# Two of 23 expert tiles summed into the token rows on TensorE instead of by scatter-add

## The diff under test

ON_CHIP = 2: the results of tiles 21 and 22 no longer go to `ys` but, in a high and a low part, to SBUF (`ys_parts`, in the odd half of `parts13`). VectorE builds for each of the two tiles a 128x1024 matrix of ones and zeros that says which token a slot belongs to. TensorE multiplies them into four PSUM banks, two row tiles each. In moe(0) TensorE adds the rows loaded from `sum_dram` by a product with the identity, and ScalarE copies the sums to `x`; in moe(1) the rows come from `out_dram`, VectorE adds the banks to them, and SyncE stores them back pair by pair. The reload waits for the 21st scatter-add. In moe(0) ScalarE's decays come earlier and its and VectorE's parts of the value weights later, four weight loads move ahead of the large ones, and SPINS[3] goes from 58 to 32. Cut from the diff: tile places, semaphore names, and VectorE's `weight_lows`, whose four pieces become functions of their own with the same operations.

```diff
@@ -35,6 +35,9 @@
 RI = 1024
 IC = RI // P
 HALF = 512
+ON_CHIP = 2
+SC = NS - ON_CHIP
+X_BANK = (4, 5, 2, 3)
 SCALE = float(1.0 / np.sqrt(HD))
 EPS, EPS_RWKV = 1e-5, 1e-12
 BIG = 1e30
@@ -48,7 +51,7 @@
 SOFT = NT * REP
 
 
-SPINS = (9, 18, 20, 58, 40, 12)
+SPINS = (9, 18, 20, 32, 40, 12)
 
 
 def turns_before(i):
@@ -611,6 +619,11 @@
                     sp.wait_ge(S["ys_ready"], 7 + n)
                     sp.dma_start(rows[:, n, :], a["L0_attn_" + name].rearrange("(a d) -> a d", a=1)
                                  .broadcast_to([P, D])).then_inc(S["rows_in"], 16)
+                sp.wait_ge(S["ys_ready"], 13)
+                sp.dma_start(Wcr[:], chunks("L0_attn_Wcr")).then_inc(S["small_in"], 16)
+                for n, (tile, src) in enumerate(((Wv, "L0_attn_Wv"), (Wr, "L0_attn_Wr"), (Wo, "L0_attn_Wo"))):
+                    sp.wait_ge(S["ys_ready"], 14 + n)
+                    sp.dma_start(tile[:], chunks(src)).then_inc(S["small_in"], 16)
                 ck_dram, cv_dram = chunks("L0_attn_Wck"), chunks("L0_attn_Wcv")
                 for c in range(DC):
                     sp.wait_ge(S["ys_ready"], 2 * T // P + 1 + c)
@@ -619,10 +632,6 @@
                     half = slice(n * IC // 2, (n + 1) * IC // 2)
                     sp.wait_ge(S["ys_ready"], 2 * T // P + 3 + n)
                     sp.dma_start(Wcv[:, half], cv_dram[:, half]).then_inc(S["cv_in"], 16)
-                sp.wait_ge(S["ys_ready"], 2 * T // P + 5)
-                sp.dma_start(Wcr[:], chunks("L0_attn_Wcr")).then_inc(S["small_in"], 16)
-                for tile, src in ((Wv, "L0_attn_Wv"), (Wr, "L0_attn_Wr"), (Wo, "L0_attn_Wo")):
-                    sp.dma_start(tile[:], chunks(src)).then_inc(S["small_in"], 16)
 
             def moe(f):
 
@@ -639,18 +648,27 @@
                 if f == 0:
                     mixing_weights()
 
+            def load_sums(f):
+
+                sp.wait_ge(S["added"], 16 * SC * (f + 1))
+                for n in range(NT // 2):
+                    pair = slice(2 * n, 2 * n + 2)
+                    sp.dma_start(x[:, pair, :], sum_tiles[f][:, pair, :]).then_inc(pair_in[n], 16)
+
             attention_weights(0)
             moe(0)
-            sp.wait_ge(S["added"], 16 * NS)
+            load_sums(0)
+            attention_weights(1)
+            moe(1)
+            load_sums(1)
             for n in range(NT // 2):
                 pair = slice(2 * n, 2 * n + 2)
-                sp.dma_start(x[:, pair, :], sum_tiles[0][:, pair, :]).then_inc(pair_in[n], 16)
-            attention_weights(1)
-            moe(1)
+                sp.wait_ge(S["x_ready"], NT // 2 + n + 1)
+                sp.dma_start(sum_tiles[1][:, pair, :], x[:, pair, :]).then_inc(S["stored"], 16)
+            sp.wait_ge(S["stored"], 16 * NT // 2)
             sp.wait_ge(S["saved"], 16)
             sp.wait_ge(S["spare_in"], 16 * 2)
             sp.wait_ge(S["halves_in"], 16 * NT * 2)
-            sp.wait_ge(S["added"], 16 * NS * 2)
 
 
         @block.gpsimd
@@ -763,8 +781,8 @@
             def scatter(f, tau):
 
                 pool.wait_ge(S["ys_ready"], NS * f + tau + 1)
-                if NS * f + tau:
-                    pool.wait_ge(S["added"], 16 * (NS * f + tau))
+                if SC * f + tau:
+                    pool.wait_ge(S["added"], 16 * (SC * f + tau))
                 pool.indirect_dma_start(
                     out=sums[f], out_offset=bass.IndirectOffsetOnAxis(ap=row_of[:, tau:tau + 1], axis=0),
                     in_=ys[:, tau % 2, :], in_offset=None, compute_op=ALU.add).then_inc(S["added"], 16)
@@ -775,14 +793,13 @@
                 gather(f, 0)
                 gather(f, 1)
                 pool.wait_ge(S["row_ready"], f + 1)
-                for tau in range(NS):
+                for tau in range(SC + 1):
                     if tau + 2 < NS:
                         gather(f, tau + 2)
                     if tau == 1:
                         pool.wait_ge(S["halves_in"], 16 * NT * (f + 1))
                     if tau:
                         scatter(f, tau - 1)
-                scatter(f, NS - 1)
 
             def rwkv():
 
@@ -909,8 +926,12 @@
             def take_ys(f, tau):
                 par = tau % 2
                 act.wait_ge(S["down_done"], NS * f + tau + 1)
+                if tau >= SC:
+                    act.activation(ys_parts[:, tau - SC, 0, :], ps[:, 7, 0:D], ACT.Copy, scale=slot_wts[:, tau:tau + 1]
+                                   ).then_inc(S["ys_ready"], 1)
+                    return
                 if tau >= 2:
-                    act.wait_ge(S["added"], 16 * (NS * f + tau - 1))
+                    act.wait_ge(S["added"], 16 * (SC * f + tau - 1))
                 else:
                     act.wait_ge(S["slot_wts_ready"], f + 1)
                 act.activation(ys[:, par, :], ps[:, 7, 0:D], ACT.Copy, scale=slot_wts[:, tau:tau + 1]).then_inc(S["ys_ready"], 1)
@@ -945,8 +966,14 @@
                 take_xs(f, 1)
                 for tau in range(NS):
                     silu(f, tau)
-                    if f == 0 and tau == NS - 1:
-                        split_cv(0)
+                    if tau == NS - 1:
+                        if f == 0:
+                            decays(0, 1)
+                        take_ys(f, tau - 1)
+                        take_hid(f, tau)
+                        if f == 0:
+                            decays(1, 6)
+                        continue
                     if 0 < tau < NS - 1:
                         take_xs(f, tau + 1)
                     if tau + 2 < NS:
@@ -962,8 +989,6 @@
                     if f == 0 and tau == NS - 2:
                         for c in range(DC):
                             split_ck(c)
-                    if f == 0 and tau == NS - 1:
-                        split_cv(1)
                 take_ys(f, NS - 1)
 
             def split_ck(c):
@@ -974,6 +999,13 @@
                 half = slice(n * IC // 2, (n + 1) * IC // 2)
                 act.wait_ge(S["cv_in"], 16 * 2)
                 act.activation(cv_high[:, half], Wcv[:, half], ACT.Copy).then_inc(S["wk_high"], 1)
+
+            def decays(first_t, last_t):
+
+                act.wait_ge(S["rows_in"], 16 * 6)
+                for t in range(first_t, last_t):
+                    act.activation(decT[:, t, :], rows[:, 5, :], ACT.Exp, scale=small[:, C_LEFT + t:C_LEFT + t + 1]
+                                   ).then_inc(S["dec_done"], 1)
 
             def deviations(level, half, k=1):
 
@@ -1050,17 +1082,20 @@
                 act.activation(rg[:, n % 4, 0:D], ps[:, n % 4, 0:D], ACT.Sigmoid).then_inc(S["cr_sig"], 1)
 
             def rwkv():
+                decays(6, NT)
                 act.wait_ge(S["small_in"], 16 * 4)
                 act.activation(cr_high[:], Wcr[:], ACT.Copy).then_inc(S["wk_high"], 1)
+                for n in range(NT // 2):
+                    act.wait_ge(S["x_sum"], n + 1)
+                    act.activation(x[:, 2 * n:2 * n + 2, :].rearrange("p t d -> p (t d)"), ps[:, X_BANK[n], :], ACT.Copy
+                                   ).then_inc(S["x_ready"], 1)
                 act.wait_ge(S["xT_edge"], 1)
                 act.activation(xT_high[:, :, 0:1], xT[:, :, 0:1], ACT.Copy).then_inc(S["xT_high"], 1)
-                act.wait_ge(S["rows_in"], 16 * 6)
-                for t in range(NT):
-                    act.activation(decT[:, t, :], rows[:, 5, :], ACT.Exp, scale=small[:, C_LEFT + t:C_LEFT + t + 1]
-                                   ).then_inc(S["dec_done"], 1)
                 deviations(OUTER, 0, 2)
                 outer(0)
                 deviations(FIRST_NORM, 0)
+                for n in range(2):
+                    split_cv(n)
                 deviations(OUTER, 1, 2)
                 first_norm(0)
                 take(0)
@@ -1345,6 +1380,31 @@
                         out=xsT[:, par, 1, c, :], in0=ps[:, 4 + par, c * P:(c + 1) * P], scalar=cols[:, c, N2:N2 + 1],
                         in1=xsT[:, par, 0, c, :].bitcast(F32), op0=ALU.mult, op1=ALU.subtract).then_inc(S["xsT_ready"], 1)
 
+            def one_hots(f):
+
+                link(dve.tensor_tensor(source[:, 1, SC:], source[:, 0, SC:], source[:, 2, SC:], ALU.add))
+                link(dve.tensor_scalar(source[:, 1, SC:], source[:, 1, SC:], 1.0 / P, None, ALU.mult))
+                dve.wait_ge(S["up_done"], NS * f + NS - 1)
+                for k in range(ON_CHIP):
+                    for t in range(NT):
+                        last = dve.tensor_scalar(onehot[:, k, t * P:(t + 1) * P], place16[:], source[:, 1, SC + k:SC + k + 1], float(t),
+                                                 ALU.add, ALU.is_equal)
+                    last.then_inc(S["onehot_ready"], 1)
+
+            def ys_low(f, tau):
+                dve.wait_ge(S["ys_ready"], NS * f + tau + 1)
+                dve.scalar_tensor_tensor(
+                    out=ys_parts[:, tau - SC, 1, :], in0=ps[:, 7, 0:D], scalar=slot_wts[:, tau:tau + 1],
```

(80 more changed lines are left out.)

## What the kernel has to compute

```python
x = x + 0.5 * ffn(layernorm(x))     # L0_ffn, 1024 tokens x 256 features, float32
x = x + attn(layernorm(x))          # L0_attn, an RWKV-like mixing layer with its own norms
x = x + 0.5 * ffn(layernorm(x))

def ffn(hidden):
    h = hidden + attention(rmsnorm(hidden, norm1_w), wq, wk, wv, wo)   # 16 heads, 4 kv heads, causal
    return h + moe(rmsnorm(h, norm2_w), gate_w, w1, w3, w2)

def moe(x, gate_w, w1, w3, w2):     # 8 experts, 512 hidden, the best 2 for each token
    w = softmax weights of the two chosen experts, 0 elsewhere
    out = 0
    for e in range(8):
        out = out + w[:, e:e+1] * ((silu(x @ w1[e]) * (x @ w3[e])) @ w2[e])
    return out

def attn(x):
    xln = ln(ln(x));  xs = shift(xln);  mix = xln * time_first + xs * (1 - time_first)
    v, r = xln @ Wv, sigmoid(mix @ Wr)
    dec = exp(time_decay * (T - 1 - t));  vmix = sum over t of v * dec
    x2 = x + r * (vmix @ Wo + bo)
    xc = ln(ln(x2));  kc = square(relu(shift(xc) @ Wck))
    return x2 + sigmoid(xc @ Wcr) * (kc @ Wcv)
```

## Baseline

| | |
|---|---|
| median of 3 (lowest, highest) | 1232.24 (1229.89, 1233.14) |
| profiled execution, its span | 1231.96, 1230.2 |
| mean granted TensorE clock | 0.988 |
| PE, DVE, ACT, POOL busy | 95%, 75%, 65%, 50% of the span |
| chain that ended last | PE 85%, DVE 6%, ACT 3%, DMA 2%, issue 2% |
| scatter-adds to `sum_dram` on that chain | 1% of the span, those to `out_dram` 1% |
| product of a 128x512 float32r operand (L1640 to L1642) | one each 0.23 |
| decays times rows, L1868, 32 passes of 128x256 float32 | 6.91 |
| spin products L1621 after the decay sums | 58 in 12.68 |

### Profiler output for the unedited kernel

How to read it: one execution, slowest core, us unless ns; L and a number is a source line. 1 busy time by engine, 2 the same in 40 slices (tenths; PEclk the granted TensorE clock), 3 DMA queues, 4 the chain that set the end, 5 groups by cost and what they waited for, 6 DMA issues and landing times.

```text
span 1230.2 us, 19010 instructions
## 1 busy us (share of the span) xinstructions
PE 1164.1 (95%) x6636; PEld 976.0 (79%) x6636; DVE 924.9 (75%) x1966; ACT 795.6 (65%) x1557; POOL 610.8 (50%) x453
## 2 busy tenths in 40 slices
PE   4899999999999899997998899999999999999995
PEld 3788888888888678884687688888888888858884
DVE  6777887887887777766787777787787788687772
ACT  5666676666666467775565766676666666557773
POOL 3666666666671235541001395775775763125552
PEclk9999999999999999999999999999999999989999
DMA  5100100100023643353101000000010011663332
GB/s 182 39 1 1 40 1 1 39 1 1 2 65 109 204 137 64 66 116 81 57 1 42 32 1 1 12 28 1 7 34 2 1 52 18 220 201 55 51 51 33
DMA packets 49070, 63.05 MB, mean 51 GB/s; under 512 B 5856, under 2 KB 36192, under 8 KB 48800
## 3 DMA queue, kind: packets, MB, share of 16 engines
q1 hardware_dynamic: 35728, 45.58, 11.2%
q0 software_dynamic: 11136, 14.16, 7.7%
q10 hardware_dynamic: 2112, 2.10, 0.5%
HBM read 50.55 MB, written 12.58 MB: 51 GB/s over the span
## 4 chain that ended last, share of the span: by engine, by line
PE 85%; DVE 6%; ACT 3%; DMA 2%; issue 2%; POOL 1%; POOLq 0%; SPq 0%; DVEq 0%; ACTq 0%
PE ps L1640 21%; PE ps L1642 21%; PE ps L1641 20%; PE ps L1710 10%; PE ps L1805 6%; PE ps L1621 2%; PE ps L1791 2%; DMA sum_dram<-ys,row_of 1%; PE ps L1762 1%; ACT probs L839 1%; DMA out_dram<-ys,row_of 1%; DVE stats L1391 1%; DVE h L1236 1%; PE ps L1868 1%; PE ps L1739 1%
## 5 line engine op out<-in xcount | busy, mean ns | idle before, releaser
L839 ACT ACTIVATE probs<-ps,negmax 128x128 f32<-128x128 f32 (+7 forms) x256 | 189.6, 741 | 89.0 <-DVE negmax L1214 85.7
L845 ACT ACTIVATE probsT<-ps 128x512 fp32r<-128x512 f32 x288 | 170.2, 597 | 112.1 <-PE ps L1710 110.7
L1220 DVE TENSOR_TENSOR probsT<-ps,probsT 128x512 fp32r<-128x512 f32 x288 | 195.8, 685 | 46.3 <-ACT probsT L845 44.2
L1214 DVE CUSTOM_DVE_ANT_0 ps<-ps,causal 128x128 f32<-128x128 f32 (+7 forms) x256 | 193.2, 761 | 28.8 <-PE ps L1642 26.7
L692 POOL TENSOR_TENSOR crossed<-crossed,rope 128x512 f32<-128x512 f32 x70 | 90.5, 1292 | 192.9 <-ACT crossed L825 192.9
L1710 PE MATMUL ps<-square,probs 128*128 128x128 f32 x1152 | 171.0, 273 | 5.7 <-ACT probs L839 5.3
L1710 PEld LDWEIGHTS ps<-square,probs 128*128 128x128 f32 x1152 | 141.0, 140 | 35.0 <-issue 4.2
L1337 DVE TENSOR_TENSOR parts<-experts,parts 128x1024 fp32r<-128x1024 f32 x92 | 112.2, 1225 | 56.8 <-ACT parts L889 56.8
L1236 DVE SCALAR_TENSOR_TENSOR h<-ps,rowinv,h 128x256 f32<-128x256 f32 x256 | 123.3, 482 | 35.8 <-PE ps L1642 27.2
L1640 PE MATMUL ps<-keysT,queriesT 128*128 128x512 f32 (+4 forms) x384 | 142.1, 370 | 3.1 <-DVE straight L1190 1.4
L1641 PE MATMUL ps<-keysT,queriesT 128*128 128x512 f32 (+4 forms) x384 | 131.1, 341 | 0.0
(11 more groups left out here) (264 smaller groups left out, 2848.4 us busy)
## 6 DMA issues: line engine op xcount, KB each, us to landing
experts<-in_L_ffn_w_dram SPq DMA_DIRECT2D x48, 512.0 KB, 7.0
w_in<-in_L_ffn_wq_dram SPq DMA_DIRECT2D x8, 512.0 KB, 3.9
wo_in<-in_L_ffn_wo_dram SPq DMA_DIRECT2D x8, 512.0 KB, 5.7
rows_dram<-probs ACTq DMA_DIRECT2D x4, 512.0 KB, 3.1
probs<-in_L_attn_x_dram SPq DMA_DIRECT2D x2, 512.0 KB, 4.5
w_in<-in_L_ffn_wk_dram SPq DMA_DIRECT2D x8, 128.0 KB, 4.7
straight<-in_L_ffn_wv_dram SPq DMA_DIRECT2D x2, 512.0 KB, 6.3
rope<-in_c_rope_dram SPq DMA_DIRECT2D x1, 1024.0 KB, 5.3
```

Of the source, the lines that this page charges most:

```text
L839: act.activation(probs[:, i % 2, k, 0:w], ps[:, 2 * slot_n:2 * slot_n + 2, :].rearrange("p b n -> p (b n)")[:, at:at + w], ACT.Exp, bias=n ...
L845: act.activation(probsT[:, m % 3, 0, :], ps[:, 4 + m % 2, :], ACT.Copy).then_inc(S["probsT_high"], 1)
L1214: dve.tensor_tensor_reduce(out=row, in0=row, in1=causal[:, T - w:T], scale=-1.0, scalar=LARGEST, op0=ALU.add, op1=ALU.min, accum_out=negma ...
L1220: dve.tensor_tensor(probsT[:, m % 3, 1, :], ps[:, 4 + m % 2, :], probsT[:, m % 3, 0, :].bitcast(F32), ALU.subtract).then_inc(S["probsT_low ...
```

## Forecast, written ahead of the run

The prediction took the serial chain of scatter-adds, not any compute engine, to bound both ends of the expert phase. 1232.2 - 5.4 (first phase) + 1.2 (end) = 1228.0, stated as 1227.8; range 1223.5 to 1231.5.

## On the chip

New time over old: 0.9915, so faster.

| | before | after |
|---|---|---|
| median of 8 | 1232.01 | 1221.41 |
| lowest, highest | 1229.89, 1234.88 | 1218.04, 1226.45 |
| profiled execution, its span | 1231.96, 1230.2 | 1219.8, 1217.9 |
| mean granted TensorE clock of that execution | 0.988 | 0.997 |

The ratio after/before is 0.9915 (95% interval 0.990 to 0.993), 10.6 us faster by the medians. The forecast was 1227.8, with a range from 1223.5 to 1231.5: the direction was right, but the 4.4 us forecast are less than half of the 10.6 measured.

What follows compares the result with a forecast made beforehand.

Steps and rivals of the forecast that it cites:

- The chain of scatter-adds as the limit: Around both ends of the expert phase: serial scatter-adds set the time; without two links the first pair is ready 6.8 us earlier.
- The new path behind ScalarE's last result: End of first phase: low part about 0.5, products about 1.4, copy 0.6; first pair ready near 563.6.
- What ScalarE takes back: After the first phase: ScalarE loads the square root's table (1.28) only after the fourth copy; VectorE waits some 1.3.
- First phase in all: End of first phase: 6.8 us earlier, less VectorE's wait of some 1.3, booked as 5.4 gained.
- The losses feared on the other side: Both phases: last first-phase result 2 later, last gatings 1 later, final stores 2 later than booked; time 1234.
- The end of the kernel: End of second phase: last store goes out 2.0 later than the last scatter, lands in 3.0 instead of 3.8; 1.2 lost.

## Afterwards

### Why the prediction was right in direction and wrong in size

- **The chain of scatter-adds as the limit (right).** The forecast was that neither compute nor the reload sets the time behind the expert tiles, but the scatter-adds, one after another. After the change rwkv's first statistics start at 562.98 instead of 570.43. Of these 7.45, 1.21 were there at tile 21 already (counted from 0; tile 22 is the last) and 6.24 belong to the change; forecast 6.8. The new path behind ScalarE's last result took 3.00 (559.98 to 562.98). The forecast's terms for it, a low part of 0.5, products of 1.4 and a copy of 0.6, add up to 2.5 and so to 563.3; it said 563.6, which is 2.84. The last result itself came 0.43 later than before, measured from tile 21 (9.16 against 8.73).
- **What ScalarE takes back (right).** The forecast booked 1.3 because the square root's table could no longer be loaded during the wait. VectorE stood 1.58 for ScalarE's first deviation, whose table load ran from 567.00 to 568.28; before the change it stood 0.27 there, so 1.31 were taken back. The Trainium skill's page "ScalarE: Activation LUTs", section "What ACT_TABLE_LOAD costs", gives about 1283 ns for the load, and by that the trace agrees (1.28). It adds a drain of about 1380 ns for each switch to a different set of functions, which this trace does not show: the load started 0.02 after ScalarE's instruction before it, and the deviation 0.01 after the load ended. The measurement decides.
- **First phase in all (right).** Forecast 5.4 gained. The earlier decays and the fewer spin products cannot be what gave it: before the change ScalarE already stood idle for 7.13 ahead of its first deviation, and nothing up to the point measured here waits for a spin product of TensorE. In the timelines the same ScalarE instruction of rwkv moved by 4.92 against tile 21, and by 4.91 or 4.92 in each of the six traces that have this part of the change. Another 0.67 came between tile 20 and tile 21 (0.4 to 0.7 in the six traces); its cause was not settled. With the second phase put back to 23 scatter-adds, the kernel took 1226.8, 4.8 less than the kernel before beside it (1231.57). With only the four weight loads moved earlier and all scatter-adds kept, the statistics came 1.34 earlier against tile 21 and the kernel no sooner (1231.59).
- **The losses feared on the other side (small).** The forecast's way to a slower kernel was that the last result of the first phase comes 2 later, the one-hots delay the last gating (VectorE's product with ScalarE's `gated` values) by 1 in both phases, and the final stores land 2 later than booked. Measured were 0.43 for the last result, no delay of the gating by the one-hots (VectorE still waited 0.24 and 0.26 for ScalarE there), and stores that landed sooner than booked.
- **The end of the kernel (wrong, the failed step).** The forecast booked 1.2 lost: the last store would go out 2.0 later than the last scatter-add did and land in 3.0 instead of 3.8. What followed the landing before, 4.7 us with nothing in them (1221.70 + 3.8 to 1230.2), was tacitly kept as if it closed any program. The first half held: the last store went out 4.0 after ScalarE's last result (1214.8 - 1210.8; forecast 4.1) and landed in about 2.4. The second half did not: only about 0.7 followed that landing, so 3.50 were gained, since 7.1 instead of 10.6 pass from the last result to the end. The long end belongs to GpSimd, not to the landing or to SyncE's wait for it. After its last instruction the program needs 6.3 to 6.9 more to end: 6.9 before the change (1223.26 to 1230.2), 6.8 with the second phase put back, 6.8 with one late scatter-add added to the changed kernel, 6.3 with one late multiplication of 0.61, which moves no data by DMA. That last one made the stretch from VectorE's last addition to the end 7.0 instead of 3.1; the same multiplication started 7.4 before the last addition's end left it at 3.2. What GpSimd does in that time no trace shows. In the changed kernel GpSimd's last instruction ends at 1205.26, 12.6 ahead of the end, so there is room for its close beside the last tiles. Mis-sized: a loss of 1.2 was a gain of 3.50, which makes 4.7 of the miss of 6.4 between 1227.8 and 1221.4.
- **The clock (missing in the sum).** The gains at the two ends make 9.1 (0.67 + 4.92 + 3.50); the medians differ by 10.6, and by 13.35 when the changed kernel was run again (1219.0 against 1232.35). The rest went with TensorE's granted clock, which the forecast did not book at all. Executions of the changed kernel fall into groups: near 1218 to 1220 with means of 0.995 to 0.999 (7 of 12), near 1223 with 0.991 to 0.993, near 1226.4 with 0.987 or 0.988. The kernel before had 0.982 to 0.992 in 36 executions. Part of that is only in the mean: in 560 to 570 the granted clock was 0.83 before, after TensorE had stood 5.79 for the decays, and in its 11.2 us of idle end 0.74; neither stretch delays anything in these two kernels by itself (the first transposes of rwkv started 0.70 behind ScalarE's start on their input before and 0.65 after). After the change the first is filled with placing products, and its clock was 1.00 in all six traces. The Trainium skill's page "TensorE: Matmul & The Clock Gate", section "What's actually happening", calls the throttled state the default, which activity releases; by that rule the trace of the kernel before agrees, with 0.50 (the 1.2 GHz level) from 566 to 569 after the idle stretch and 1.00 (2.4 GHz) from about 569 on, TensorE being busy again from 566.04.
- **What the sum does not reach (open).** Other falls of the clock, at 700 and from 1080 to 1100 in the profile before, stand where the further steps of 1.64 and 1.03 arose between the two profiles, and were absent in the profile after. The change does not always keep them away: of the six traces with its first part, two have the fall at 700 (0.84), as both traces without it do. Nor is it well explained by chance among executions. With one more GpSimd instruction near its end (a late multiplication, a late scatter-add or the early multiplication) the changed kernel has the same work for TensorE, and its end takes 3.9, 5.5 or 0.1 longer. Less that, their medians are 8.5 or 8.6 below the kernel before beside them, close to the 9.1, and the 20 executions lie between 1220.0 and 1224.9, where 7 of the 12 of the changed kernel itself lie between 1218.0 and 1219.8. So the part of the gain beyond 9.1 is seen with this one program only, and its cause stays open.

The main cause of the measured outcome: two scatter-adds and the waits for their landing left the path at the end of both expert phases. That gave 4.92 at the start of rwkv and 3.50 at the end of the kernel, and at the end it was GpSimd's close of 6.3 to 6.9 that left the path with them.

The range (1223.5 to 1231.5) was too narrow on its fast side, because it took the last microseconds for fixed and the clock for that of the one execution profiled.

### What to carry to other kernels

Ask which engine has the last instruction, not only which transfer lands last: here a program whose last instruction was GpSimd's took 6.3 to 6.9 more to end, after a multiplication of 0.61 as after a scatter-add, and one whose last was VectorE's took 3.1, SyncE's last store included. Work of GpSimd at the very end (a scatter-add) is worth replacing by products and plain stores even where those take as long. And when a wait is shortened, shorten what fills it on other engines: with the 58 spin products kept, statistics of rwkv that came 1.34 earlier by moved loads were worth nothing (1231.59 against 1231.57).

### What the runs showed that was not expected

- The close behind GpSimd's last instruction, 6.3 us after a multiplication, with no transfer in its last 4, and 6.8 to 6.9 after scatter-adds.
- Mean clocks compare badly between kernels with different idle ends: before the change, 0.74 in the last 11.2 us and 0.83 in 560 to 570 lower the mean by 0.004 (2.9 and 1.7 us of 1230) at no cost in time in these two kernels.
- Executions of one program differ by up to 8.4 us (1218.04 to 1226.45) along with mean clocks of 0.987 to 0.999, and one more GpSimd instruction of 0.61 that delays nothing at the end went with a median 4.9 higher (1223.9 against 1219.0).
